# A two-layer LSTM graph convolution: sigmoids written back to PSUM, VectorE steps with one PSUM operand, TensorE gate by gate

## What was changed

The SBUF tiles for sigmoids and for h in fp32 are gone. ScalarE writes the sigmoids over the gate sums in PSUM: f and i in one instruction of two banks, o in a second. VectorE's products are two instructions of 512 columns instead of one of 1024; every step instruction has one operand in PSUM and the other in SBUF, and the products i*g and h in fp32 are written over banks I and O. TensorE works on the gates in the order g, f, i, o, and waits before each bank or pair of banks for its last reader, two tiles back. The order of the instructions of a tile on VectorE and ScalarE changes as shown. The first step of both layers interleaves input transposes and tiles.

```diff
+        kept = sb("kept", [P, 2, TILE])
+        h1_out = sb("h1_out", [P, 4, TILE])
...
+        F, I, O, G = range(NQ)
+
+        def bank(j, k):
+            return j % 2 * NQ + k
...
-            def gates(layer, group, j, bank, start):
-
-                for q in range(NQ):
-                    for m, (w, part) in enumerate(PARTS):
-                        last = nc.tensor.matmul(ps[:, bank + q, :], w[:, layer, group, blk(q)],
-                                                (h_hi, h_lo)[part][:, tl(j)],
-                                                start=start and m == 0, stop=m == 2, skip_group_check=True)
-                last.then_inc(gates_ready, 1)
+            def products(layer, group, j, k, start):
+
+                for m, (w, part) in enumerate(PARTS):
+                    last = nc.tensor.matmul(ps[:, bank(j, k), :], w[:, layer, group, blk(k)],
+                                            (h_hi, h_lo)[part][:, tl(j)],
+                                            start=start and m == 0, stop=m == 2, skip_group_check=True)
+                return last
 
             def first_step(layer):
 
-                for what, j in FIRST_ORDER[layer]:
+                for what, j in FIRST_ORDER:
                     if what == "T":
                         pe.wait_ge(in_gathered[j], 16 * BPT * (layer + 1))
-                        if layer == 1 and j >= 2:
-
-                            pe.wait_ge(first_gate_read, layer * NT + j - 1)
                         for b in range(BPT):
-                            last = nc.tensor.transpose(ps[:, T_BANK[layer][j], blk(b)], in_rows[:, j, b, :],
-                                                       ident[:, :])
+                            last = nc.tensor.transpose(ps[:, bank(j, F), blk(b)], in_rows[:, j, b, :], ident[:, :])
                         last.then_inc(inT_psum, 1)
                         continue
 
-                    pe.wait_ge(in_split, layer * NT + (j + 1 if layer == 1 or j >= 2 else (j + 1) * NQ))
+                    tile = layer * TILES + j
+                    pe.wait_ge(in_split, layer * NT + j + 1)
                     if j >= 2:
-
-                        pe.wait_ge(acts_ready, layer * TILES + j - 1)
-                    gates(layer, WIH, j, j % 2 * NQ, True)
+                        pe.wait_ge(fi_ready, tile - 1)
+                    products(layer, WIH, j, G, True).then_inc(g_gate_ready, 1)
+                    if j >= 2:
+                        pe.wait_ge(c_ready, tile - 1)
+                    products(layer, WIH, j, I, True).then_inc(fi_gates_ready, 1)
+                    if j >= 2:
+                        pe.wait_ge(h_ready, tile - 1)
+                    products(layer, WIH, j, O, True).then_inc(gates_ready, 1)
 
             def gates_step(layer, t):
                 for j in range(NT):
                     tile = layer * TILES + t * NT + j
-                    bank = j % 2 * NQ
                     slot = j % ROWSLOTS
+
+                    def gathered_gate(k):
+                        for b in range(BPT):
+                            last = nc.tensor.matmul(ps[:, bank(j, k), blk(b)], rows[:, slot, b, blk(k)], ident[:, :],
+                                                    start=b == 0, stop=False,
+                                                    is_transpose=True, skip_group_check=True)
+                        return last
 
                     pe.wait_ge(gathered[slot], (16 * BPT) * (layer * LOOPED // ROWSLOTS
                                                             + (t - 1) * (NT // ROWSLOTS) + j // ROWSLOTS + 1))
 
-                    pe.wait_ge(acts_ready, tile - 1)
-                    for q in range(NQ):
-                        for b in range(BPT):
-                            last = nc.tensor.matmul(ps[:, bank + q, blk(b)], rows[:, slot, b, blk(q)], ident[:, :],
-                                                    start=b == 0, stop=False,
-                                                    is_transpose=True, skip_group_check=True)
-                    last.then_inc(rows_free, 1)
+                    pe.wait_ge(fi_ready, tile - 1)
+                    gathered_gate(G)
 
                     pe.wait_ge(h_ready, tile - NT + 1)
-                    gates(layer, WHH, j, bank, False)
+                    products(layer, WHH, j, G, False).then_inc(g_gate_ready, 1)
+
+                    pe.wait_ge(c_ready, tile - 1)
+                    gathered_gate(F)
+                    products(layer, WHH, j, F, False)
+                    gathered_gate(I)
+                    products(layer, WHH, j, I, False).then_inc(fi_gates_ready, 1)
+
+                    pe.wait_ge(h_ready, tile - 1)
+                    gathered_gate(O).then_inc(rows_free, 1)
+                    products(layer, WHH, j, O, False).then_inc(gates_ready, 1)
 
...
-                    act.wait_ge(hi_ready, tile - 1)
+                    act.wait_ge(h32_ready, tile - 1)
                 nc.scalar.activation(tanc[:, j % 2, :], cg[:, j, :], ACT.Tanh).then_inc(tanc_ready, 1)
 
             def act_first(layer):
                 act.wait_ge(biasT_ready, layer + 1)
-                for what, j in FIRST_ORDER[layer]:
+                for what, j in FIRST_ORDER:
                     if what == "T":
 
                         act.wait_ge(inT_psum, layer * NT + j + 1)
-                        nc.scalar.copy(h_hi[:, tl(j)], ps[:, T_BANK[layer][j], :]).then_inc(in_hi, 1)
+                        nc.scalar.copy(h_hi[:, tl(j)], ps[:, bank(j, F), :]).then_inc(in_hi, 1)
                         continue
                     tile = layer * TILES + j
-                    bank = j % 2 * NQ
-                    act.wait_ge(gates_ready, tile + 1)
-
-                    if layer > 0 or j >= SIGSLOTS:
-                        act.wait_ge(hi_ready, tile - SIGSLOTS + 1)
+
+                    def gate(to, k, func):
+                        return nc.scalar.activation(to, ps[:, bank(j, k), :], func,
+                                                    bias=biasT[:, layer, GATE[k]:GATE[k] + 1], scale=1.0 / Z_SCALE)
+
+                    act.wait_ge(g_gate_ready, tile + 1)
                     if layer > 0 or j >= 2:
                         act.wait_ge(c_ready, tile - 1)
-
-                    for k, q in enumerate(GATE):
-                        to = sig[:, j % SIGSLOTS, k, :] if k < 3 else cg[:, NT + j % 2, :]
-                        last = nc.scalar.activation(to, ps[:, bank + k, :], ACT.Sigmoid if k < 3 else ACT.Tanh,
-                                                    bias=biasT[:, layer, q:q + 1], scale=1.0 / Z_SCALE)
-                        if k == 0:
-                            last.then_inc(first_gate_read, 1)
-                    last.then_inc(acts_ready, 1)
+                    gate(cg[:, NT + j % 2, :], G, ACT.Tanh)
                     if j > 0:
                         tanh_c(tile - 1, j - 1, layer > 0 or j > 2)
+                    act.wait_ge(fi_gates_ready, tile + 1)
+                    gate(ps[:, bank(j, I), :], I, ACT.Sigmoid).then_inc(fi_ready, 1)
+                    act.wait_ge(gates_ready, tile + 1)
+                    gate(ps[:, bank(j, O), :], O, ACT.Sigmoid)
 
             def act_step(layer, t):
                 for j in range(NT):
                     tile = layer * TILES + t * NT + j
-                    bank = j % 2 * NQ
+                    fi = ps[:, bank(j, F):bank(j, I) + 1, :]
+                    o = ps[:, bank(j, O), :]
+                    act.wait_ge(g_gate_ready, tile + 1)
+                    act.wait_ge(c_ready, tile - 1)
+                    nc.scalar.activation(cg[:, NT + j % 2, :], ps[:, bank(j, G), :], ACT.Tanh, scale=1.0 / Z_SCALE)
+                    tanh_c(tile - 1, (j - 1) % NT)
+                    act.wait_ge(fi_gates_ready, tile + 1)
+                    nc.scalar.activation(fi, fi, ACT.Sigmoid, scale=1.0 / Z_SCALE).then_inc(fi_ready, 1)
                     act.wait_ge(gates_ready, tile + 1)
-
-                    act.wait_ge(hi_ready, tile - SIGSLOTS + 1)
-                    act.wait_ge(c_ready, tile - 1)
-                    nc.scalar.activation(sig[:, j % SIGSLOTS, :, :], ps[:, bank:bank + 3, :], ACT.Sigmoid,
-                                         scale=1.0 / Z_SCALE)
-                    nc.scalar.activation(cg[:, NT + j % 2, :], ps[:, bank + 3, :], ACT.Tanh,
-                                         scale=1.0 / Z_SCALE).then_inc(acts_ready, 1)
-                    tanh_c(tile - 1, (j - 1) % NT)
+                    nc.scalar.activation(o, o, ACT.Sigmoid, scale=1.0 / Z_SCALE)
 
...
-            def h_start(tile, j):
+            def h_high(tile, j):
 
                 dve.wait_ge(tanc_ready, tile + 1)
-                nc.vector.scalar_tensor_tensor(h32[:, j % 2, :], sig[:, j % SIGSLOTS, 2, :], H_SCALE, tanc[:, j % 2, :],
+                nc.vector.scalar_tensor_tensor(h_hi[:, tl(j)], ps[:, bank(j, O), :], H_SCALE, tanc[:, j % 2, :],
+                                               ALU.mult, ALU.mult).then_inc(hi_ready, 1)
```

(74 more changed lines are left out.)

## What the kernel has to compute

```python
N, D, C = 4096, 16, 128                       # nodes, neighbours, features
def lstm_last(seq, wih, whh, bih, bhh):       # seq: D x N x C
    def step(carry, x_t):
        h, c = carry
        g = x_t @ wih.T + h @ whh.T + (bih + bhh)
        i, f, gg, o = split(g, 4, axis=-1)
        c = sigmoid(f) * c + sigmoid(i) * tanh(gg)
        h = sigmoid(o) * tanh(c)
        return (h, c), None
    ...
def sage_conv(x, src, ...):
    msgs = x[src].reshape(N, D, C)
    return lstm_last(swapaxes(msgs, 0, 1), ...) @ wl.T + bl + x @ wr.T
h = relu(sage_conv(x, src, conv1...))
out = layernorm(x + sage_conv(h, src, conv2...))
```

## Baseline

| | value |
|---|---|
| time, median of three runs | 2957.77 us |
| profiled execution: its own time | 2958.24 us |
| its span in the profile | 2956.2 us |
| TensorE matmuls busy | 2387.6 us (81%) |
| VectorE busy | 2003.8 us (68%) |
| ScalarE busy | 1309.9 us (44%) |
| GpSimd busy | 2257.0 us (76%) |
| tanh of c: mean of one, ScalarE | 634 ns |
| tanh of g: mean of one, ScalarE | 592 ns |
| chain that ended last | POOL 75%, issue 21% |
| idle before the gathers' instructions | 609.8 us, of it issue 603.8 us |
| mean DMA rate | 186 GB/s |

### Profiler output for the unedited kernel

One profiled execution on the slowest core, in us unless ns is written; L12 is line 12 of the kernel. 1 busy time (PEld: TensorE's weight loads), 2 busy tenths in 40 slices (PEclk: granted clock), 3 DMA queues, 4 the chain that ended last, 5 costly groups with the idle time before them and its releaser, 6 DMA issues.

```text
span 2956.2 us, 40476 instructions
## 1 busy us (share of the span) xinstructions
PE 2387.6 (81%) x14660; PEld 1497.8 (51%) x14660; DVE 2003.8 (68%) x2757; ACT 1309.9 (44%) x1659; POOL 2257.0 (76%) x2062
## 2 busy tenths in 40 slices
PE   8988888888888888888888888888888888888885
PEld 4555555555555555555445555555555555555554
DVE  7766666666666666666776666666666666666667
ACT  5444444444444444444444444444444444444444
POOL 6777777777777777777477777777777777777774
PEclk9999999999999999999999999999999999999998
DMA  8666666666666666666466666666666666666663
GB/s 268 183 187 187 186 187 187 186 186 186 186 186 187 186 187 187 186 187 185 144 219 187 186 187 186 187 186 186 187 185 187 185 187 186 187 186 187 187 186 111
DMA packets 174671, 550.78 MB, mean 186 GB/s; under 512 B 36144, under 2 KB 38832, under 8 KB 174640
## 3 DMA queue, kind: packets, MB, share of 16 engines
q0 software_dynamic: 160768, 524.42, 63.0%
q1 hardware_dynamic: 13056, 25.24, 2.3%
q10 hardware_dynamic: 816, 0.79, 0.1%
HBM read 529.34 MB, written 20.97 MB: 186 GB/s over the span
## 4 chain that ended last, share of the span: by engine, by line
POOL 75%; issue 21%; PE 2%; DVE 1%; DMA 1%; ACT 0%; ACTq 0%; DVEq 0%; POOLq 0%
POOL rows L270 73%; POOL cg L256 2%; PE ps L332 1%; DVE cg L629 0%; DMA rows<-table,idx 0%; DVE stats L693 0%; PE ps L369 0%; PE ps L414 0%; DVE x_in L689 0%; PE ps L418 0%; DMA idx<-in_src 0%; DVE prod L624 0%; PE ps L386 0%; DMA cg<-in_x,idx 0%; DVE h L590 0%
## 5 line engine op out<-in xcount | busy, mean ns | idle before, releaser
L270 POOL DMA_INDIRECT rows<-table,idx x1984 | 2185.0, 1101 | 609.8 <-issue 603.8
L510 ACT ACTIVATE sig<-ps 128x1536 f32<-128x1536 f32 x496 | 719.7, 1451 | 1549.4 <-PE ps L332 1544.3
L369 PE MATMUL ps<-ident,rows 128*128 128x128 f32 x7936 | 972.5, 276 | 517.5 <-DMA rows<-table,idx 517.5
L369 PEld LDWEIGHTS ps<-ident,rows 128*128 128x128 f32 x7936 | 858.7, 140 | 756.2 <-issue 711.3
L624 DVE TENSOR_TENSOR prod<-sig,cg 128x1024 f32<-128x1024 f32 x496 | 607.6, 1225 | 852.1 <-ACT cg L512 852.1
L332 PE MATMUL ps<-h_hi,w_hi 128*128 128x512 f16 x2048 | 776.2, 379 | 3.6 <-DVE h_lo L606 3.3
L332 PE MATMUL ps<-h_lo,w_hi 128*128 128x512 f16 x2048 | 776.2, 379 | 0.0
L332 PE MATMUL ps<-h_hi,w_lo 128*128 128x512 f16 x2048 | 776.2, 379 | 0.0
L598 DVE TENSOR_TENSOR h_lo<-h,h_hi 128x512 f16<-128x512 f32 x512 | 354.4, 692 | 53.3
L594 DVE SCALAR_TENSOR_TENSOR h_hi<-sig,tanc 128x512 f16<-128x512 f32 x512 | 369.8, 722 | 0.0
L590 DVE SCALAR_TENSOR_TENSOR h<-sig,tanc 128x512 f32<-128x512 f32 x512 | 350.1, 684 | 0.0
(11 more groups left out here) (68 smaller groups left out, 333.1 us busy)
## 6 DMA issues: line engine op xcount, KB each, us to landing
rows<-table,idx POOLq DMA_INDIRECT x1984, 3.7
table<-rows SPq DMA_DIRECT2D x32, 512.0 KB, 6.5
x_in<-in_x SPq DMA_DIRECT2D x8, 256.0 KB, 8.4
h_rows<-prod SPq DMA_DIRECT2D x8, 256.0 KB, 2.0
out<-x_in SPq DMA_DIRECT2D x8, 256.0 KB, 2.0
idx<-in_src SPq DMA_DIRECT2D x1, 512.0 KB, 4.3
cg<-in_x,idx POOLq DMA_INDIRECT x32, 5.9
w_in<-in_L_gnn_conv_whh SPq DMA_DIRECT2D x2, 256.0 KB
```

What stands on the lines that cost most here:

```text
L270: nc.gpsimd.indirect_dma_start(rows[:, slot, b, :], None, table[layer], bass.IndirectOffsetOnAxis(idx[:, n, t:t + 1].bitcast(u32), 0)).the ...
L369: last = nc.tensor.matmul(ps[:, bank + q, blk(b)], rows[:, slot, b, blk(q)], ident[:, :], start=b == 0, stop=False, is_transpose=True, ski ...
L510: nc.scalar.activation(sig[:, j % SIGSLOTS, :, :], ps[:, bank:bank + 3, :], ACT.Sigmoid, scale=1.0 / Z_SCALE)
```

## Forecast, written ahead of the run

The prediction took GpSimd's gathers to bound the kernel: 2957 us less 310 us of gather excess gives about 2648 us, plus about 20 us for doubled waits and first steps gives 2665 us, range 2625 to 2770 us.

## Measured

New time over old: 0.8932, so faster.

The changed kernel takes 2641.44 us (median of four runs, 2640.55 to 2642.18) against 2957.57 us for the kernel before in the same comparison: a ratio of 0.8932, with an interval of 0.8916 to 0.8947. That is 316 us less. The profiled execution has a span of 2640.1 us at a granted clock of 0.995, as before.

A forecast was written before the change was run, and what follows sets the result against it.

The forecast's parts named there:

- The step from the shortest gathers to the gain: GpSimd's gathers in the looped steps: 1984 x (1101 - 945) ns = 310 us come off if all the excess goes.
- The reason given for the excess: Gathers averaging 1101 ns against a shortest of 942: GpSimd is held up by VectorE instructions with two SBUF inputs.
- TensorE's wait for h two tiles back: Looped steps: it closes a loop through three engines, 5.8 us per tile, about 3040 us; slower by over 0.2%: chance 0.07.
- The near limits: Looped steps, next behind GpSimd's 5.0 us per tile: TensorE at most 4.7, VectorE and ScalarE's state recurrence 4.8 to 5.1.
- the loop of ScalarE and VectorE: State recurrence per tile, tanh of c, sigmoids, five VectorE instructions: 5.1 us end to end, perhaps 4.8 with overlap.
- the doubled waits: Waits in order, expected to cost some of the gain; about 20 us added for them and the first steps.
- The sum without the allowance: Whole kernel after 310 us come off the gathers: about 2648 us, before about 20 us is added.

The follow-up runs named there:

- run 997: Not a run's number: over the whole run of the unchanged kernel before, 997 of the 1984 gathers took more than 960 ns; 2957.57 us.

## Afterwards

### Why the prediction was right

**The main cause.** The kernel is bound by GpSimd, which issues 1984 gathers one after another, each followed by about 0.3 us of issue time. In the kernel before, a gather that began while VectorE was in an instruction with two SBUF operands waited for the end of that instruction, and itself ended 0.82 us later. The changed kernel has no such instruction in the steps: the mean gather went from 1101 to 946 ns, which is 1984 x 0.155 = 308 us of the 316 us gained. With two of the six VectorE instructions again given two SBUF operands, and nothing changed on ScalarE and TensorE, the mean gather rose to 1005 ns and the time from 2641 to 2763 us; with one, to 956 ns and 2671 us. Of the gathers of the kernel before and of six variants that have such instructions in their steps, 13866 of 13888 took to within 20 ns what follows from the end of the instruction that they started in.

**The step from the shortest gathers to the gain: right.** The prediction looked at a stretch of 200 us, in which the shortest gather took 942 ns and the median one 949, took 945 ns as what all would take without the disturbance, and multiplied the difference to the mean by their number: 310 us. The gathers' busy time fell by 308.5 us. That the median stood near the shortest is a feature of this stretch and no support: over the whole run 997 of the 1984 gathers were stretched and the median was 985 ns. The shortest is what carried the step, since in the changed kernel the mean came down to it.

**The reason given for the excess: right, and the split of the product is not part of it.** The prediction put the excess down to VectorE instructions with two SBUF inputs. The change does two things to them: it moves one operand to PSUM, and it splits the wide product of 1024 columns. With the new order, the product kept wide but read from PSUM, and only the addition behind it left with two SBUF operands, the kernel took 2680 us; the same with all operands in SBUF took 2859 us. That is 279 of the 316 us without the split, and the 490 gathers that began in the wide product took 946 ns on the mean. So the split is no part of the cause once the operands are in PSUM: what was left of the excess came from gathers that began in the addition. What the prediction did not see is that the split alone, made in the kernel before with all operands left in SBUF, is a second way to about half of it: 2793 us. The gather waits for the rest of the instruction that it meets, and the rest of one of 1.22 us is longer than that of one of 0.69. In the kernel before, the 493 gathers that began in the wide product make up 236 us of the excess of 309 us, and the 497 that began in the subtraction for the low half of h another 71. The gains of the split and of the PSUM operands do not add.

**The new order of the instructions: no gain of its own beside narrow products, 100 us beside a wide one.** With all operands in SBUF the new order took 2791 us and the old one 2793 us when the product was split, but 2859 against 2959 us when it was wide. Where in VectorE's work a gather starts decides how long it waits, and the order moves that. The change with operands in PSUM but in the old order was not tried.

**TensorE's waits per bank: necessary.** With the sigmoids in PSUM the banks are held until VectorE has read them. With TensorE waiting for the whole set of banks before it starts on a tile, and the order of the gates kept, the kernel took 3872 us (one run) although its gathers took only 945 ns: a loop of TensorE, ScalarE and VectorE of 7.15 us per tile closes. Some 156 us of this time came with a granted TensorE clock that fell to 0.5 for parts of 95 tiles, which made a tile 8.83 us long. The prediction named TensorE's wait for h two tiles back as the way to a slower outcome, at 5.8 us per tile. In the changed kernel that wait stands ahead of the last gate only, and in a stretch of 200 us it held TensorE at no time: TensorE works on the gates that are free while VectorE finishes with the others.

**The near limits: sized rightly, and one of them very near.** The prediction gave TensorE 4.7 us per tile at most and the loop of ScalarE and VectorE 4.8 to 5.1 us, against GpSimd's 5.0, and added about 20 us for it, together with the doubled waits. In a stretch of 200 us of the changed kernel no gather waited for anything but issue time, and TensorE was busy for 181.9 us, 4.5 us per tile. The two sigmoids written back to PSUM took 1008 ns (1.0 us estimated), and VectorE's instructions with an operand in PSUM 678 to 691 ns (0.70 estimated). But one turn of the loop that did not wait for TensorE, from tanh of c at 1604.94 us to the next at 1609.86, took 4.92 us: the loop stayed below GpSimd's 5.0 by 0.08 us, which is closer than the prediction could tell from its figures. The sum without the allowance, 2648 us, is nearer to the measured 2641 than the 2665 forecast. The 7 us of the gain that lie outside the gathers are in the end of the kernel: behind the last gather it ran for 35.2 us instead of 43.2. Which of the edits shortened it was not tried.

**The Trainium skill.** The page "SBUF — State Buffer", section "Who interferes with whom", says that a VectorE instruction with two SBUF inputs contends with a GpSimd instruction that reads SBUF. The traces here agree: gathers that began inside such an instruction ended 0.81 to 0.83 us after its end, whatever part of it was left as long as that was more than about 0.125 us, and in the changed kernel none was stretched (at most 963 ns in 1984). The same page, section "SBUF: two separate sides", says that of the two the one which starts first holds the shared ports for its whole length, and the other is blocked. That fits where VectorE was first. Where the gather was first the measurement decides against it: with all operands in SBUF and the new order, 485 of the 496 products of f and c started while a gather ran, and took 692 ns on the mean, as the others did. The first section also reports that `tensor_tensor` did not stall a DMA in an earlier test, and infers the reason from what the generation of descriptors needs. That does not carry over to these gathers, whose row numbers lie in SBUF: in the kernel before, one that began 0.43 us into a `tensor_tensor` with two SBUF inputs took 1.61 us instead of 0.94. Whether it is the reading of the row numbers that is held, or something else in the gather, no run here separates.

### What to carry to other kernels

Where GpSimd's gathers bound a kernel, compare their mean over the whole run with the shortest in the trace: the excess times their number is what VectorE takes from them. The median of one stretch can hide it (949 ns here, with half of all gathers of the run stretched). Give VectorE instructions that have two SBUF inputs one input in PSUM, which took away the whole excess here (308.5 us of gathers), or keep them short: splitting the wide one gave 166 us for three lines, without touching anything else. PSUM operands hold banks longer, so the producer must then wait bank by bank, or the gain turns into a loss (2641 against 3872 us).

### What the runs showed of the hardware

An engine that isn't the bottleneck got busier per product (1380 ns for two narrow ones against 1225 for the wide one) and the kernel 5.6% faster. A hold costs only the rest of the instruction that a gather meets near its own start: in the run with all operands in SBUF a gather at 1701 us, shown below with the product that started 0.58 us behind it, was not stretched, although it ran beside it. Nor was the product, with its 0.69 us.

```profile
1700.84 0.95 POOL L272 DMA_INDIRECT rows<-table,idx  x1 [0.30 <-issue]
...
1701.42 0.69 DVE L640 TENSOR_TENSOR kept<-s,cg 128x512 f32<-128x512 f32 x1 [0.89 <-ACT s L522]
```

So the number of such instructions does not set the cost: two of six already gave a mean gather of 1005 ns, and six of six only 1016.
